# Local attention stages with the turned inputs ahead of a projection, a shifted last bias and a last feed-forward in free banks, and the key copy of the first attention in another place

## The chip, the cores and the metric

One core of a Trainium2 chip runs the whole kernel. The metric is the device time of one execution in microseconds (us), as the median of several runs. The engines are TensorE (PE; its weight loads are PEld), VectorE (DVE), ScalarE (ACT), GpSimd (POOL) and SyncE (SP), which issues the DMAs.

## The reference, cut to what matters

The input is x, 16 sequences of 256 tokens with 128 features, float32. Four layers follow one another, each on a normalised x and each with its result added to x:

```
attention a:  16 query heads, 4 key heads of 64; rotary; causal mask; softmax; @ Wo
local stack:  DEPTH = 2 layers, each on y = layernorm(x):
                h = shift_token(y)              # upper 64 features one token later
                q, k, v = split(h @ wqkv)       # 8 heads of 64, INNER = 512
                q, k = l2norm, scale, rotary_xpos
                y = y + local_attention(q, k, v) @ wo      # windows of 64 tokens
                h = layernorm(shift_token(y)) * lg + lb
                a, g = split(h @ w1 + b1)       # HID = 341 each
                y = y + (a * gelu(g)) @ w2 + b2
attention b:  16 heads of 8, tanh codes of queries and keys, mean values
local stack:  the same weights once more
```

## The kernel before

`build` runs `setup`, `attention_a`, `local_stack` ("l"), `attention_b`, `local_stack` ("m"). Each stage writes one program per engine by hand: helpers wait on counting semaphores, issue one operation and raise their own semaphore, and a loop at the end of each engine's program calls them in a fixed order. Nothing is planned by a scheduler; the order of the calls is the order on the engine.

**First attention.** PE loops over steps `i`, eight per sequence. `turn_keys` transposes the rotated keys of a sequence into PSUM bank `JOB` (L522), ACT's `turned_keys` (L661) copies them out as kT, and `turn_queries` (L522 too) may write the bank again only after that: it waits for `kT` where `m % 4 == 0`. ACT's loop calls, in this order, `turned_queries`, `exps(i - 1, 0)` (L681), `turned_in`, `turned_probs(i - 3)` (L691), `exps(i - 1, 1)`, `turned_keys`.

**Local stack.** y is held transposed (features by tokens) in `yT`, so that shifting by a token is an offset in the free dimension. A job `j` is one sequence in one layer (32 jobs), `m` a pair of them (`LAST` = 16), and `t` counts the steps of the outer loop (0 to 18). Step `t` projects and attends for pair `t`, finishes pair `t - 1`, runs the feed-forward of pair `t - 2` and returns pair `t - 3`. The eight PSUM banks are `SC` (0, 1: scores), `PT` (2: turned probabilities, turned inputs, variance, turned outputs), `PV` (3: weighted values and the output projection), `QK` (4, 5: projected queries and keys), `ONE` (6: values and turned queries or keys) and `FF` (7: everything of the feed-forward).

- `turn_in(b)` (PE, L920) transposes the normalised inputs of pair b into `PT`; it waits for `pT`, DVE's copy of the probabilities out of that bank (`turned_probs`, L1442). ACT (L1208) and DVE (L1380, `turned_in`) each copy one half of the features to `yT`. Both must have finished before PE's next `turn_probs` (L1027) writes the bank. It runs in steps 0 to 6. `turn_back(m)` (L1129) transposes the final `yfin` into `PT`, and DVE's `returned` (L1498) adds it to x and, in stack "l", takes the layer norm statistics (L417, L420). It runs in steps 11 to 18.
- `project(job(t, 0), 1)` (L937) fills `QK`; ACT squares it (L1220), DVE sums the squares (`sums`, L1415 and a small tensor_scalar at L1417) and rotates (`rotate`, L1395, L1399), POOL adds (`added`, L1568) and scales (`scaled`, L1577).
- `attended` (DVE, L1449) adds the output projection (PE L1061, bank `PV`) to `yT`; PE's `centre` (L1073) waits for it, and on `centre` hang the variance, the normalisation `hn` (L1457) and, on ACT, the next squares.
- Feed-forward: `widen` (L1097) writes one 512-column product after the other to bank `FF`, three for `gelu` (ACT, L1309) and three for `gate` (DVE, L1469), and each waits until the one before it has been read. `narrow` (L1110, L1114) writes `FF` too, `update` (DVE) reads it. In the last layer `update` is two operations of 64 partitions (L1487), because the bias tile `yb` made by POOL's `biased` (L1609, one operation of 128 x 257) is shifted and `yfin` is not.
- `keep_clock` (L411) issues matmuls of 512 columns whose result nobody reads.

In one PE step the order around the change is:

```
                    turn_keys(job(t - 1, 1), 0)
                    project(job(t, 0), 1)
                    if t >= 1:
                        turn_in(t + 1)
                    turn_back(t - 3)
                    turn_probs(job(t - 1, 0), 1, 0)
```

## Time and profile before

| | before |
|---|---|
| median of 3 runs | 2470.95 us (2470.7 to 2475.43) |
| the profiled execution | 2461.95 us, of which span 2460.2 us |
| PE busy | 2229.4 us (91%), granted clock 0.992 on average |
| DVE, ACT, POOL busy | 1855.6 (75%), 1532.3 (62%), 1299.8 us (53%) |
| DMA | 14.16 MB, mean 6 GB/s |

The stages lie at about 74 to 672 us (first attention), 672 to 1437 ("l"), 1437 to 1695 (attention b) and 1695 to 2460 us ("m"). A timeline row gives the start and the duration in us, engine, line, operation, output and input tiles with sizes, and in brackets how long the engine had been idle before it and what ended that. A duration with x4 covers four instructions, and it includes the tail of the last one, which overlaps with the next row.

### The profile page before, as it was taken

How to read it: one execution, taken by the hardware profiler on the slowest of the kernel's cores; microseconds unless marked ns; L12 is line 12 of the kernel's file. 1: busy time of each engine (PE TensorE's matmuls, PEld its weight loads, DVE VectorE, ACT ScalarE, POOL GpSimd, SP SyncE). 2: the span in 40 equal slices, each digit the busy share in tenths (PEclk: the TensorE clock that was granted, in tenths of full speed). 3: DMA queues.
4: the chain of work that ended last, by engine and by line, in shares of the span. 5: the costliest groups of instructions: out<-in, count | busy, mean ns of one | idle time of the engine just before them, and what ended most of it. 6: DMA issues, size and time to landing. Idle time of an engine off the chain costs nothing. (4 is left out here: it accounts for less than half of the span.)

```text
span 2460.2 us, 51505 instructions
## 1 busy us (share of the span) xinstructions
PE 2229.4 (91%) x18412; PEld 1309.9 (53%) x18412; DVE 1855.6 (75%) x4375; ACT 1532.3 (62%) x3710; POOL 1299.8 (53%) x1080
## 2 busy tenths in 40 slices
PE   1999999999979999999999879998899999999996
PEld 1565666656545555655555533333456565655553
DVE  6678777777678888888888625545888888887883
ACT  2566666666646666666666547773666666666663
POOL 0556566566556566665665400001666666666661
PEclk9999999999999999999999989999999999999999
DMA  4000000000000000000000000000000000000000
GB/s 143 1 2 1 1 1 1 2 1 1 1 1 1 2 2 1 2 1 2 2 1 2 1 1 1 1 1 1 1 2 2 1 2 2 1 6 10 6 6 13
DMA packets 14127, 14.16 MB, mean 6 GB/s; under 512 B 3194, under 2 KB 11572, under 8 KB 13876
## 3 DMA queue, kind: packets, MB, share of 16 engines
q1 hardware_dynamic: 13876, 10.87, 1.5%
q8 instruction: 150, 2.46, 0.4%
q14 instruction: 101, 0.83, 0.1%
HBM read 8.77 MB, written 2.10 MB: 4 GB/s over the span
## 5 line engine op out<-in xcount | busy, mean ns | idle before, releaser
L681 ACT ACTIVATE a_ex<-a_sc,a_neg_max 128x256 f32<-128x256 f32 x512 | 255.9, 502 | 129.9 <-DVE a_neg_max L765 129.8
L852 POOL TENSOR_TENSOR a_pr<-a_ex,a_inv 128x512 f32<-128x512 f32 x256 | 260.8, 1039 | 88.4 <-DVE a_inv L776 88.4
L1600 POOL TENSOR_TENSOR l_pr<-l_pr,l_inv 128x512 f32<-128x512 f32 x128 | 132.3, 1040 | 154.4 <-DVE l_inv L1433 154.3
L835 POOL TENSOR_TENSOR a_qk<-a_r 128x512 f32<-128x512 f32 x80 | 102.0, 1275 | 211.7 <-DVE a_r L742 211.7
L1600 POOL TENSOR_TENSOR m_pr<-m_pr,m_inv 128x512 f32<-128x512 f32 x128 | 132.3, 1039 | 147.4 <-DVE m_inv L1433 147.2
L765 DVE CUSTOM_DVE_ANT_0 a_sc<-a_ps,bias_a 128x256 f32<-128x256 f32 x512 | 193.1, 414 | 0.0
L1568 POOL TENSOR_TENSOR m_qk<-m_r 128x1024 f32<-128x1024 f32 x64 | 150.7, 2355 | 64.0 <-PE m_ps L977 40.8
L1568 POOL TENSOR_TENSOR l_qk<-l_r 128x1024 f32<-128x1024 f32 x64 | 150.8, 2355 | 62.6 <-PE l_ps L977 41.2
L1864 ACT ACTIVATE b_hidden<-b_ps,b_b 128x1024 f32<-128x1024 f32 x128 | 141.0, 1111 | 40.6 <-PE b_ps L1735 39.8
L1270 ACT ACTIVATE m_pr<-m_ps,m_neg_max 128x128 f32<-128x128 f32 x512 | 144.1, 377 | 7.9 <-DVE m_neg_max L1424 7.3
L1270 ACT ACTIVATE l_pr<-l_ps,l_neg_max 128x128 f32<-128x128 f32 x512 | 144.1, 377 | 7.9 <-DVE l_neg_max L1424 7.3
L1577 POOL TENSOR_TENSOR m_qk<-m_qk,m_rn 128x1024 f32<-128x1024 f32 x64 | 121.7, 1902 | 49.0 <-ACT m_rn L1233 46.5
L558 PE MATMUL a_ps<-a_kT,a_qT 64*128 64x256 f32 x1024 | 145.2, 402 | 0.1
L1577 POOL TENSOR_TENSOR l_qk<-l_qk,l_rn 128x1024 f32<-128x1024 f32 x64 | 121.7, 1902 | 42.5 <-ACT l_rn L1233 40.0
L570 PE MATMUL a_ps<-ident,a_pr 128*128 128x128 f32 x1024 | 140.1, 280 | 0.2
L570 PEld LDWEIGHTS a_ps<-ident,a_pr 128*128 128x128 f32 x1024 | 109.7, 141 | 43.6 <-issue 37.1
L740 DVE TENSOR_TENSOR a_r<-a_ps,rope_a 128x512 f32<-128x512 f32 (+1 forms) x96 | 57.5, 599 | 94.4 <-PE a_ps L517 89.8
L937 PE MATMUL l_ps<-wqkv_l,l_yT 128*128 128x512 f32 x256 | 123.4, 605 | 4.5 <-DVE l_r L1399 4.5
L937 PE MATMUL m_ps<-wqkv_l,m_yT 128*128 128x512 f32 x256 | 122.0, 599 | 4.5 <-DVE m_r L1399 4.5
L596 PE MATMUL a_ps<-a_pT,a_v 128*64 128x512 f32 x512 | 124.0, 605 | 0.8 <-ACT a_pT L691 0.8
L558 PEld LDWEIGHTS a_ps<-a_kT,a_qT 64*128 64x128 f32 x1024 | 88.1, 186 | 58.2 <-issue 41.4
L1097 PE MATMUL m_ps<-m_hn,w_l 128*128 128x512 f32 (+1 forms) x192 | 102.6, 616 | 6.0 <-DVE m_hn L1457 2.2
(276 smaller groups left out, 5837.2 us busy)
## 6 DMA issues: line engine op xcount, KB each, us to landing
out<-x SPq DMA_DIRECT2D x8, 256.0 KB, 2.3
wqkv_l<-in_L_ffn_wqkv SPq DMA_DIRECT2D x1, 1536.0 KB, 8.3
w_l<-in_L_ffn_w SPq DMA_DIRECT2D x1, 682.0 KB, 9.8
wqkv_a<-in_L_attn_a_Wq SPq DMA_DIRECT2D x1, 512.0 KB, 4.2
wo_l<-in_L_ffn_wo SPq DMA_DIRECT2D x1, 512.0 KB, 9.6
wo_a<-in_L_attn_a_Wo SPq DMA_DIRECT2D x4, 128.0 KB, 2.9
setup_signed<-const_signed_a SPq DMA_DIRECT2D x1, 256.0 KB, 2.7
setup_dist<-const_dist_a SPq DMA_DIRECT2D x1, 256.0 KB, 2.9
```

Source lines behind the costliest of these rows:

```text
L558: pe.matmul(ps[:, SC + 2 * (i % 2) + e, k * T:(k + 1) * T], qT[rows, t, j, :], kT[rows, b % 2, j // BLK, :], start=True, stop=True).then_i ...
L570: ins = pe.transpose(ps[:, PT + k, (2 * e + c) * P:(2 * e + c + 1) * P], pr[:, (2 * i + k) % 4, e, c * P:(c + 1) * P], w.ident[:])
L596: ins = pe.matmul(ps[64 * e:64 * e + 64, OUT, :], v[:, b % 2, c, 2 * blk + e, :], pT[:, g % 2, e, c].rearrange("p r q -> p (r q)"), start= ...
L681: nc.scalar.activation(ex[:, i % 2, k, e, :], sc[:, i % 2, k, e, :], ACT.Exp, bias=neg_max[:, i % 2, k, e:e + 1], scale=-1.0, accum_out=to ...
L765: nc.vector.tensor_tensor_reduce(out=sc[:, i % 2, k, e, :], in0=ps[:, SC + 2 * (i % 2) + e, k * T:(k + 1) * T], in1=w.bias_a[:, t, slot_he ...
L852: nc.gpsimd.tensor_tensor(pr[:, u % 4], ex[:, i % 2, k], inv[:, i % 2, k, :].unsqueeze(2).broadcast_to((P, 2, T)), ALU.mult).then_inc(s["p ...
L937: ins = pe.matmul(ps[:, QK + c, :], yT[:, seq(j), i * P:(i + 1) * P], w.wqkv_l[:, layer(j), INNER * c:INNER * (c + 1)], start=True, stop=True)
L1270: ins = nc.scalar.activation(pr[:, n % 2, e, c, :], ps[:, SC + e, c * P:(c + 1) * P], ACT.Exp, bias=neg_max[:, n % 2, e, c:c + 1])
L1568: nc.gpsimd.tensor_tensor(qk[:, n % 2, :], r1[:], r2[:], ALU.add).then_inc(s["added"], 1)
L1577: nc.gpsimd.tensor_tensor(by_head, by_head, rn[:, n % 2, :].unsqueeze(2).broadcast_to((P, 2 * HL, DH)), ALU.mult).then_inc(s["qkn"], 1)
L1600: nc.gpsimd.tensor_tensor(pr[:, n % 2, e], pr[:, n % 2, e], inv[:, n % 2, e, :].unsqueeze(2).broadcast_to((P, 4, P)), ALU.mult).then_inc(s ...
L1864: nc.scalar.activation(hidden[:, u % 4], ps[:, b:b + 2, :], ACT.Tanh, bias=w.b1_b[:, 0:1]).then_inc(s["hidden"], 1)
```

## The change

- **First attention:** ACT's `turned_keys` moves ahead of `turned_probs(i - 3)` and `exps(i - 1, 1)`.
- **Every local step:** PE issues `turn_in` and `turn_back` ahead of `project(job(t, 0), 1)`. DVE does `turned_in` and `returned` ahead of `sums(job(t, 0), 0)`, with `normalise_in` behind the sums, and `attended(job(t - 2, 1))` ahead of the last `maxima`.
- **Last layer:** POOL's bias is two operations of 64 partitions, the upper one from a token further on, with a wait of POOL on itself behind each; `update` is one operation of 128 x 256.
- **Last pair of each stack (m = 15):** the six products of `widen` go to six banks, so that `widen` waits for `hn` alone (`gate` now waits for `gelu` itself); the two of `narrow` go to `PV` and `SC`; six `keep_clock` matmuls are spread over step 17, on bank `ONE`.

```diff
@@ attention_a, ACT
                     turned_in(sequence_at(i, 6))
+                    turned_keys(sequence_at(i, 3))
                     turned_probs(i - 3)
                     exps(i - 1, 1)
-                    turned_keys(sequence_at(i, 3))
@@ local_stack
+        def wide_bank(m, part, c):
+            if m < LAST - 1:
+                return FF
+            return (QK + 1, ONE, FF)[c] if part == 0 else (SC, SC + 1, QK)[c]
+        narrow_bank = lambda m, at: FF if m < LAST - 1 else (PV, SC)[at]
@@ PE, widen and narrow
                         pe.wait_ge(s["hn"], m + 1)
-                        if c >= 1:
+                        if c >= 1 and m < LAST - 1:
                             pe.wait_ge(s["gelu"], HIDT * m + c)
+                    elif m == LAST - 1:
+                        pe.wait_ge(s["hn"], m + 1)
...
-                    else:
+                    elif m < LAST - 1:
                         pe.wait_ge(s["y_new"], j)
@@ PE, order of a step
                     variance(t - 2)
+                    if t == LAST + 1:
+                        keep_clock(pe, w, ps[:, ONE, :], 2)
...
                     widen(t - 2, 1, 0)
+                    if t == LAST + 1:
+                        keep_clock(pe, w, ps[:, ONE, :], 1)
...
                     turn_keys(job(t - 1, 1), 0)
+                    if t >= 1:
+                        turn_in(t + 1)
+                    turn_back(t - 3)
+                    if t == LAST + 1:
+                        keep_clock(pe, w, ps[:, ONE, :], 1)
                     project(job(t, 0), 1)
-                    if t >= 1:
-                        turn_in(t + 1)
-                    turn_back(t - 3)
...
                     narrow(t - 2, 0)
+                    if t == LAST + 1:
+                        keep_clock(pe, w, ps[:, ONE, :], 1)
...
                     narrow(t - 2, 1)
+                    if t == LAST + 1:
+                        keep_clock(pe, w, ps[:, ONE, :], 1)
@@ DVE, gate and update
+                    if m == LAST - 1:
+                        dve.wait_ge(s["gelu"], HIDT * m + c + 1)
...
-                    for half in range(2):
-                        rows = slice(64 * half, 64 * half + 64)
-                        ins = nc.vector.tensor_tensor(yfin[rows, at, :], ps[rows, FF, 0:T], yb[rows, at, half:T + half], ALU.add)
-                        if half == 0:
-                            st.did(ins)
-                    ins.then_inc(s["y_new"], 1)
+                    nc.vector.tensor_tensor(yfin[:, at, :], ps[:, narrow_bank(m, at), 0:T], yb[:, at, 0:T], ALU.add).then_inc(s["y_new"], 1)
@@ DVE, order of a step
+                    attended(job(t - 2, 1))
                     maxima(job(t - 1, 0), 1, 1)
-                    attended(job(t - 2, 1))
...
-                    sums(job(t, 0), 0)
                     if t >= 1:
                         turned_in(t + 1)
+                    returned(t - 3)
+                    sums(job(t, 0), 0)
                     normalise_in(t + 2)
-                    returned(t - 3)
@@ POOL, biased
+                    k = j - (DEPTH - 1) * QB
+                    nc.gpsimd.tensor_tensor(yb[0:HALF, j % 2, 0:T], yT[0:HALF, seq(j), 0:T], w.b2_l[0:HALF, layer(j), 0:T],
+                                            ALU.add).then_inc(s["y_bias_lo"], 1)
+                    pool.wait_ge(s["y_bias_lo"], k + 1)
+                    nc.gpsimd.tensor_tensor(yb[HALF:P, j % 2, 0:T], yT[HALF:P, seq(j), 1:T + 1], w.b2_l[HALF:P, layer(j), 1:T + 1],
+                                            ALU.add).then_inc(s["y_bias"], 1)
+                    pool.wait_ge(s["y_bias"], j + 1)
```

## Rows read from the trace of the kernel before

**Rows 1.** Stages "l", "m": length, busy time of PE, PEld, DVE, ACT, POOL, granted clock, DMA.

```profile
672.00:1437.00 765.00, 703.37 (x6396) 422.19 (x6396) 619.68 (x1087) 474.78 (x1099) 460.79 (x356) 0.99 0.01 1
1695.00:2461.00 766.00, 701.47 (x6396) 421.27 (x6396) 611.95 (x1024) 474.89 (x1099) 460.87 (x356) 0.99 0.01 4
```

**Rows 2.** Waits of PE, first attention: total us, times, longest.

```profile
PE a_ps L522 <- ACT a_kT L661: 19.1, 15, 1.6
```

**Rows 3.** Timeline of PE, first attention, where a sequence begins.

```profile
316.71 1.94 PE L596 MATMUL a_ps<-a_pT,a_v 128*64 128x512 f32 x8
319.95 0.63 PE L522 MATMUL a_ps<-ident,a_qk 128*128 128x128 f32 x4 [1.30 <-ACT a_kT L661]
```

**Rows 4.** Timeline of ACT, the same place.

```profile
317.79 0.56 ACT L691 COPY a_pT<-a_ps 128x512 f32<-128x512 f32 x1
...
319.25 0.56 ACT L661 COPY a_kT<-a_ps 128x512 f32<-128x512 f32 x1
```

**Rows 5.** Groups of instructions, PE, stage "m": busy us, mean ns, idle before.

```profile
L1027 PE MATMUL m_ps<-ident,m_pr 128*128 128x128 f32 x512 | 78.2, 275 | 16.3 <-DVE m_yT L1380 7.5 <-DVE x L1498 5.9 <-POOL m_pr L1600 1.2
L1073 PE MATMUL m_ps<-m_yT,centre 128*128 128x512 f32 x32 | 18.0, 644 | 11.9 <-DVE m_yT L1449 11.9
```

**Rows 6.** Timeline of PE, one step of "m" with turned inputs.

```profile
1862.64 1.13 PE L1073 MATMUL m_ps<-m_yT,centre 128*128 128x512 f32 x2 [0.28 <-DVE m_yT L1449]
...
1870.87 1.98 PE L937 MATMUL m_ps<-wqkv_l,m_yT 128*128 128x512 f32 x4
1872.69 0.60 PE L920 MATMUL m_ps<-ident,m_y 128*128 128x128 f32 x4
1874.43 0.63 PE L1027 MATMUL m_ps<-ident,m_pr 128*128 128x128 f32 x4 [1.14 <-DVE m_yT L1380]
```

**Rows 7.** Timeline of DVE, the same step.

```profile
1870.73 0.68 DVE L1442 COPY m_pT<-m_ps 128x512 f32<-128x512 f32 x1
...
1872.58 0.99 DVE L1417 TENSOR_SCALAR m_ss<-m_ss 128x16 f32<-128x16 f32 x1
1873.60 0.69 DVE L1380 COPY m_yT<-m_ps 64x512 f32<-64x512 f32 x1
```

**Rows 8.** Timeline of POOL, the same step.

```profile
1873.49 0.73 POOL L1609 TENSOR_TENSOR m_yb<-m_yT,b_l 128x257 f32<-128x257 f32 x1
```

**Rows 9.** Timeline of PE, one step of "m" with outputs.

```profile
2305.28 1.13 PE L1073 MATMUL m_ps<-m_yT,centre 128*128 128x512 f32 x2 [1.47 <-DVE m_yT L1449]
...
2313.51 1.98 PE L937 MATMUL m_ps<-wqkv_l,m_yT 128*128 128x512 f32 x4
...
2316.95 0.63 PE L1027 MATMUL m_ps<-ident,m_pr 128*128 128x128 f32 x4 [1.01 <-DVE x L1498]
```

**Rows 10.** Timeline of DVE, the same step.

```profile
2296.51 0.88 DVE L1487 TENSOR_TENSOR m_yfin<-m_ps,m_yb 64x256 f32<-64x256 f32 x2
...
2299.47 0.75 DVE L1417 TENSOR_SCALAR m_ss<-m_ss 128x16 f32<-128x16 f32 x1
...
2304.09 0.69 DVE L1424 TENSOR_REDUCE m_neg_max<-m_ps 128x4 f32<-128x512 f32 x1
2304.81 0.42 DVE L1449 TENSOR_TENSOR m_yT<-m_yT,m_ps 128x257 f32<-128x257 f32 x1
```

**Rows 11.** Timeline of POOL, the same step.

```profile
2299.46 0.73 POOL L1609 TENSOR_TENSOR m_yb<-m_yT,b_l 128x257 f32<-128x257 f32 x1
2300.35 0.61 POOL L1591 COPY m_v<-m_v 64x512 f32<-64x512 f32 x1 [0.16 <-POOL m_yb L1609]
```

**Rows 12.** Timeline of PE, the last feed-forward of "m".

```profile
2437.74 2.07 PE L1097 MATMUL m_ps<-m_hn,w_l 128*128 128x512 f32 x2 [2.23 <-DVE m_hn L1457]
...
2453.10 1.56 PE L1110 MATMUL m_ps<-m_gT,w_l 128*128 128x256 f32 x6 [0.97 <-DVE m_yfin L1487]
2455.64 0.66 PE L1129 MATMUL m_ps<-ident,m_yfin 128*128 128x128 f32 x4 [0.97 <-DVE m_yfin L1487]
```

**Rows 13.** A stretch of it, columns as in rows 1.

```profile
2438.00:2442.00 4.00, 3.98 (x8) 1.63 (x8) 0.69 (x1) 0.89 (x2) 0.00 (x0) 0.61 0.00 0
```

More of the change, by code:

```diff
@@ L870, in local_stack @@
                                    "qT_ps kT_ps qT kT scored n_max exps inverse probs pT_ps pT pv oT wo y_attn "
-                                   "centred sq2 var ln_var rstd hn wide gelu gated w2 y_bias y_new back x_done stored "
+                                   "centred sq2 var ln_var rstd hn wide gelu gated w2 y_bias y_bias_lo y_new back x_done stored "
                                    "ln_in rstd_in y_norm")
@@ L1096, in widen @@
                     lo, k = HID * part + P * c, CHUNKS[c]
-                    pe.matmul(ps[0:k, FF, :], w.w1_l[:, layer(2 * m), lo:lo + k], hn[:], start=True, stop=True).then_inc(s["wide"], 1)
+                    pe.matmul(ps[0:k, wide_bank(m, part, c), :], w.w1_l[:, layer(2 * m), lo:lo + k], hn[:], start=True, stop=True).then_inc(s["wide"], 1)
                 def narrow(m, at):
@@ L1109, in narrow @@
                         if last(j):
-                            ins = pe.matmul(ps[:, FF, 0:T], w.w2_l[0:k, layer(j), c, :], gT[0:k, c, at, 1:T + 1],
+                            ins = pe.matmul(ps[:, narrow_bank(m, at), 0:T], w.w2_l[0:k, layer(j), c, :], gT[0:k, c, at, 1:T + 1],
                                             start=(c == 0), stop=(c == HIDT - 1))
@@ L1308, in gelu @@
                         act.wait_ge(s["gated"], HIDT * (m - 1) + c + 1)
-                    nc.scalar.activation(gel[0:k, c, :], ps[0:k, FF, :], ACT.Gelu,
+                    nc.scalar.activation(gel[0:k, c, :], ps[0:k, wide_bank(m, 1, c), :], ACT.Gelu,
                                          bias=w.b1_l[0:k, layer(2 * m), 1, c:c + 1]).then_inc(s["gelu"], 1)
@@ L1468, in gate @@
                         dve.wait_ge(s["pads"], 1)
-                    nc.vector.scalar_tensor_tensor(out=gT[0:k, c, :, 1:T + 1], in0=ps[0:k, FF, :].rearrange("p (b k) -> p b k", b=2),
+                    nc.vector.scalar_tensor_tensor(out=gT[0:k, c, :, 1:T + 1], in0=ps[0:k, wide_bank(m, 0, c), :].rearrange("p (b k) -> p b k", b=2),
                                                    scalar=w.b1_l[0:k, layer(2 * m), 0, c:c + 1],
@@ L1608, in biased @@
                         pool.wait_ge(s["y_new"], j - 1)
-                    nc.gpsimd.tensor_tensor(yb[:, j % 2, :], yT[:, seq(j), 0:T + 1], w.b2_l[:, layer(j), :], ALU.add).then_inc(s["y_bias"], 1)
+                    if not last(j):
+                        nc.gpsimd.tensor_tensor(yb[:, j % 2, :], yT[:, seq(j), 0:T + 1], w.b2_l[:, layer(j), :], ALU.add).then_inc(s["y_bias"], 1)
+                        return
+                    k = j - (DEPTH - 1) * QB
[5 more added lines that the diff above has]
+                    pool.wait_ge(s["y_bias"], j + 1)
                 for t in range(LAST + 2):
```

## Prediction

> **What bounds the kernel now.** I read the stages by time first. Both local stacks are 765 to 766 us long with PE busy for 703 and 701 us at a granted clock of 0.99, DVE for 620 and 612, ACT for 475, POOL for 461 [rows 1]. The table above says the same of the whole. So PE is the bound, and what an edit is worth is the time that PE stands still. A move on DVE or ACT is worth nothing unless PE waits at its end. The two stacks run one program, so I work out "m" and count twice.
>
> PE's waits in the first attention have one large entry: L522, the transposes of the queries, waits for ACT's copy of the keys, 15 times, 19.1 us [rows 2]. In the groups of "m", the `turn_probs` of L1027 wait 7.5 us for `turned_in` on DVE and 5.9 us for `returned`, and `centre` waits 11.9 us for `attended` [rows 5]. In a step with turned inputs the two gaps are 0.28 and 1.14 us [rows 6], in a step with outputs 1.47 and 1.01 us [rows 9]. At the end of a stack PE is idle between any two products of the feed-forward [rows 12].
>
> **Part 1, key copy in the first attention.** L522 starts at 319.95 after a gap of 1.30 us, behind L596 which ended 318.65 [rows 3]. ACT begins the copy at 319.25; its place in the new order is that of L691, 317.79 [rows 4]. A copy of 0.56 us ends at 318.35, 0.3 us before PE could use it. The whole wait goes: 19.1 us. What is late next: `turned_probs` and one pair of `exps` come 0.56 us later on ACT, and DVE's inverses, POOL's products and PE's `turn_probs` of two steps later hang on them. If no slack covered it, 15 x 0.56 = 8.4 us would come back; no wait of PE on those engines stands beside the 19.1 us in size. Bounds 10.7 to 19.1; I take 19.1, since PE would arrive with 1.3 us of earlier time only at work whose inputs were made a step before.
>
> **Part 2, turned inputs ahead of the projection (steps 1 to 6).** Before: L937 at 1870.87, L920, a gap, L1027 at 1874.43, 3.56 us in all [rows 6]. After: `turn_in` must wait for the copy L1442 that empties bank `PT`, which ends 1870.73 + 0.68 = 1871.41 [rows 7]; with the 0.14 us between the end of L1380 (1874.29) and L1027 (1874.43) [rows 6, 7], PE starts at 1871.55. That is a new gap of 0.68 us, with the projection queued behind it. Then the transposes, 0.60 us less the 0.16 us tail that the L937 row shows (1.98 us long, the next row 1.82 later), so 0.44; then the projection 1.82. Sum 0.68 + 0.44 + 1.82 = 2.94, gain 0.62 us. The two copies out of `PT` (0.69 us on DVE, L1380 [rows 7]) now run under the projection. Six steps, two stacks: 7.4 us.
>
> Is DVE later for it? It idles until the transposes are done (about 1872.2), copies until 1872.9, and then sums (1.2 us, from the end of L1442 to L1417) and clamps. Before, the clamp L1417, on 16 numbers per partition, took 0.99 us [rows 7]. In the other step it took 0.75 us and ended at 2300.22, just after POOL's L1609 ended at 2300.19 [rows 10, 11]: it waits for POOL's operation. Now it falls at 1874.1, with L1609 on POOL until 1874.22 [rows 8], so it ends about 1874.3, and the normalisation starts where it did (1873.60 + 0.69 = 1874.29 before). The idle time is paid by the stall that goes. The squares on ACT come behind a `gelu` that itself waits for PE.
>
> **Part 3, turned outputs ahead of the projection (steps 11 to 15; 16 to 18 have no projection).** Before 2316.95 - 2313.51 = 3.44 us [rows 9], after 2.94 as above: 0.50 us x 5 x 2 = 5.0 us. In stack "l" the layer norm statistics now lie ahead of the sums as well; they lay behind them before, ahead of the same rotation, so DVE's total is the same. Parts 2 and 3 together: at most the old gaps, (7.5 + 5.9) x 2 = 26.8 us [rows 5]; at worst the new gap and the later projection (0.68 + 0.44 us in 22 steps) cost up to 24.6 us; I take the middle case, 12.4, because it is worked out by start times.
>
> **Part 4, `attended` and `update`.** In a step with outputs `attended` ends at 2304.81 + 0.42 = 2305.23 and `centre` starts at 2305.28; PE was free at 2303.81 [rows 9, 10]. Taken from in front of it: the maxima (0.72 us from start to start), and for each of two updates two halves of 0.88 us against one operation, which I price like `attended`, 0.42 us [rows 10]: 0.46 x 2. Together 1.64 us, so the new end is 2303.59 and the gap of 1.47 us closes with 0.2 us to spare. In the earlier steps 0.72 us stands against 0.28. The maxima are late by 0.4 us at most, behind ACT's square of `centre`, which comes first there. Of 11.9 us of idle time per stack [rows 5] I leave 0.6 for step 16, where PE's output projection is what is awaited: 11.3 x 2 = 22.6 us.
>
> The price is on POOL: one bias operation of 0.73 us [rows 11] becomes two of 64 partitions, each of the same 256 columns. The trace has no such pair; the bounds are half of 0.73 each (the work follows partitions) and 0.73 each plus a wait of 0.16 [rows 11]; L1591 takes 0.61 us on 64 partitions of 512 columns, so I take 0.65 and a wait, in all 0.8 us more, twice a step. POOL has 461 of 766 us of work [rows 1], so it hides there. It would not if L1417 on DVE, which asks while the first half runs, had to wait for the second too: 0.8 us on the way to `centre`, 0.6 after the spare, 12 times, 7 us. In the trace L1417 slips into the 0.16 us between L1609 and L1591 [rows 10, 11], and the first half leaves the same opening, so I count nothing. The Trainium skill, page "SBUF — State Buffer", section on two separate sides, says the port pair shared by VectorE and GpSimd is an exclusive lock for a whole instruction, and whoever starts first has it. By that rule the opening could also be lost; the trace agrees with the lock, and shows DVE winning.
>
> **Part 5, the last feed-forward.** From the first L1097 (2437.74) to `turn_back` (2455.64) it takes 17.90 us [rows 12]. The first pair took 2.07 us after a gap of 2.23, and the clock over the next 4 us was 0.61 [rows 12, 13]; a pair at full clock issues in 1.82 / 2 = 0.91 us [rows 6]. After: six pairs back to back, two `keep_clock` pairs and the transposes of pair 14: 8 x 0.91 + 0.44 = 7.7 us. Then 0.2 and a gate of 0.75 (estimate, from DVE's copies of 512 columns at 0.68 to 0.69 us [rows 7]): 8.7. Two `narrow` of 1.4 each less the tail [rows 12] with a `keep_clock` behind each: 4.6. In all 13.3, so 4.6 us gained; the second update ends inside the last `keep_clock`. The two `keep_clock` pairs ahead fill the gap of 2.23 us with 1.8 and delay nothing if the clock holds. Bounds 3 (clock at half for part of it) to 6 us. Two stacks: 9.2 us.
>
> **Sum.** 19.1 + 12.4 + 22.6 + 9.2 = 63.3 us. Against the profiled execution, 2461.95 - 63.3 = 2398.7. The median of the runs is 9.0 us above that execution; I subtract from the median: 2470.95 - 63.3 = 2407.7 us.
>
> **The rivals.**
> - *The forecast*, all parts within their terms: about 2407. Chance 0.64.
> - *POOL's second half holds DVE's clamp.* It speaks for it that L1417 is stretched to POOL's end wherever they meet [rows 10, 11]; against it, that it slipped in there. 7 us back: 2415. Chance 0.12.
> - *ACT gives back in the first attention.* The displaced exponentials show as a new wait of PE: 8.4 us back, 2416. Chance 0.10.
> - *The wait moves into the front of the projection.* The new gap before `turn_in` makes everything that hangs on `QK` late (squares, rotation, next projection). Parts 2 and 3 give nothing or cost: 12.4 us to 24 us back, 2420 to 2432. For it: rotation and projection follow within 0.1 us now. Against: ACT has the squares behind a `gelu`. Chance 0.09.
> - *The change does not do what it says*, since another releaser stands directly behind each of the four waits: within 0.2% of 2471. Only one releaser per gap is visible. Chance 0.02.
> - *Slower: the clock falls.* The new gap of 0.68 us comes in 22 steps. After the one long gap of 2.23 us PE ran at 0.61 for 4 us [rows 12, 13]; if each new gap did this, with 1.6 us lost, it would cost 34 us, and if the half clock (1.2 of 2.4 GHz) held for longer than 3 us of lost time in each of the 22 steps it would eat the 63 us and the kernel would be slower, 2480. Against it: gaps of 1.47 and 1.01 us stand in every output step now [rows 9], and the stack's clock is 0.99 [rows 1]. The Trainium skill ("TensorE: Matmul & The Clock Gate") also says idle stretches throttle the engine; the rows show which ones did. Chance 0.03.
>
> **How the numbers follow.** The time is that of the likeliest case, 2407. Downwards the range takes in more of the old gaps gone, a better tail, and an after that lies like the profiled run (2398.7, less 4): 2395. Upwards it takes in the second and third rivals together and the beginning of the fourth: 2424. A change under 0.2% (5 us) could not be told from none here. Faster 0.95, same 0.02, slower 0.03.
>
> **What the changed profile would show.** Step 1: the wait of L522 on a_kT gone, no new wait of PE on `exps` or `a_pr`. Steps 2 and 3: a gap of about 0.7 us before L920 and L1129, named L1442, and none before L1027; steps about 0.6 us shorter. Step 4: `centre` without idle time, L1417 not ending at the end of the second half of the bias. Step 5: from `hn` to the last `turn_back` about 13.3 us at a clock of 1.0. The forecast is wrong if the gaps come back under another name, above all L1417 or the squares in front of `centre`.

## The result, and the profile after

| | before | after |
|---|---|---|
| median in the runs made together | 2470.83 us (2470.7 to 2475.43, 4 runs) | 2387.23 us (2385.66 to 2389.12, 4 runs) |
| the profiled execution (span) | 2461.95 us (2460.2) | 2388.52 us (2386.5) |
| PE busy, granted clock | 2229.4 us (91%), 0.992 | 2222.8 us (93%), 0.994 |

The ratio is 0.9658 (interval 0.9641 to 0.9674): 3.4% faster. The forecast was 2407, range 2395 to 2424: right in sign and in the likeliest case, 20 us too slow and outside its own range. The profiled executions differ by 73.4 us, the medians by 83.6; the sum of the parts was 63.3.

The first lines of the profile's page and the two stacks of the changed kernel (columns as in [rows 1]):

```profile
span 2386.5 us, 51570 instructions
PE 2222.8 (93%) x18436; PEld 1312.7 (55%) x18436; DVE 1818.9 (76%) x4343; ACT 1528.9 (64%) x3710; POOL 1321.1 (55%) x1112
```

```profile
653.00:1391.00 738.00, 699.27 (x6409) 423.01 (x6409) 602.04 (x1072) 473.80 (x1100) 471.58 (x373) 0.99 0.01 1
1648.00:2387.00 739.00, 699.33 (x6408) 422.90 (x6407) 593.04 (x1008) 473.50 (x1099) 471.22 (x370) 0.99 0.01 4
```

Each stack is 27 us shorter, PE is busy for 2 to 4 us less in it, DVE for 18 to 19 us less and POOL for some 10 us more. So nearly all of the time came out of PE's idle time, as argued. In the first attention the wait of L522 on ACT is gone from PE's list; its longest entries are now those that stood behind it before:

```profile
PE a_ps L522 <- DVE a_r L742: 2.2, 2, 1.6
PE a_ps L522 <- POOL a_qk L835: 1.7, 1, 1.7
```

A step with turned inputs, PE and then DVE (answering to [rows 6, 7]; `turn_in` is L928 now, `project` L945, `turn_probs` L1035, the clamp L1437):

```profile
1820.84 0.63 PE L985 MATMUL m_ps<-ident,m_qk 128*128 128x128 f32 x4 [0.33 <-ACT m_qT L1272]
1822.02 0.63 PE L928 MATMUL m_ps<-ident,m_y 128*128 128x128 f32 x4 [0.56 <-DVE m_pT L1462]
1822.49 1.88 PE L945 MATMUL m_ps<-wqkv_l,m_yT 128*128 128x512 f32 x4
1824.21 0.60 PE L1035 MATMUL m_ps<-ident,m_pr 128*128 128x128 f32 x4
```

```profile
1821.19 0.68 DVE L1462 COPY m_pT<-m_ps 128x512 f32<-128x512 f32 x1
1822.69 0.69 DVE L1400 COPY m_yT<-m_ps 64x512 f32<-64x512 f32 x1 [0.81 <-PE m_ps L928]
1823.41 1.22 DVE L1435 TENSOR_REDUCE m_ss<-m_sq 128x16 f32<-128x1024 f32 x1
1824.67 0.17 DVE L1437 TENSOR_SCALAR m_ss<-m_ss 128x16 f32<-128x16 f32 x1
```

The forecast's new gap ahead of `turn_in` is there, 0.56 us for 0.68, and none ahead of `turn_probs`. A step with outputs, PE around `centre` (L1081), and POOL and DVE around the split bias (answering to [rows 9 to 11]):

```profile
2240.55 1.12 PE L957 MATMUL m_ps<-wqkv_l,m_yT 128*128 128x512 f32 x2
2241.51 1.02 PE L1081 MATMUL m_ps<-m_yT,centre 128*128 128x512 f32 x2
2242.37 1.10 PE L957 MATMUL m_ps<-wqkv_l,m_yT 128*128 128x512 f32 x2
```

```profile
2236.74 0.72 POOL L1630 TENSOR_TENSOR m_yb<-m_yT,b_l 64x256 f32<-64x256 f32 x1
2237.54 0.73 POOL L1633 TENSOR_TENSOR m_yb<-m_yT,b_l 64x256 f32<-64x256 f32 x1
```

```profile
2236.84 0.66 DVE L1437 TENSOR_SCALAR m_ss<-m_ss 128x16 f32<-128x16 f32 x1
2240.34 0.41 DVE L1507 TENSOR_TENSOR m_yfin<-m_ps,m_yb 128x256 f32<-128x256 f32 x1
2240.67 0.41 DVE L1469 TENSOR_TENSOR m_yT<-m_yT,m_ps 128x257 f32<-128x257 f32 x1
```

`centre` has no idle time. DVE's clamp is stretched to 0.66 us and ends at 2237.50, with POOL's first half at 2237.46 and ahead of the second at 2237.54. A half costs POOL what the whole did (0.73 [rows 11]). The tail of "m", PE (answering to [rows 12]; `widen` is L1107, `narrow` L1120, `turn_back` L1139, `keep_clock` L411):

```profile
2366.72 1.88 PE L411 MATMUL m_ps<-wqkv_l,ident 128*128 128x512 f32 x4
2369.11 1.12 PE L1107 MATMUL m_ps<-m_hn,w_l 128*128 128x512 f32 x2 [0.51 <-DVE m_hn L1477]
...
2372.23 4.46 PE L1107 MATMUL m_ps<-m_hn,w_l 128*128 128x512 f32 x10
2377.52 1.56 PE L1120 MATMUL m_ps<-m_gT,w_l 128*128 128x256 f32 x6 [0.84 <-DVE m_gT L1491]
```

From the first product (2369.11) to the last `turn_back` (it starts at 2381.95) it is 12.84 us against 17.90 [rows 12]; I had forecast 13.3.

I measured every trace in the same two ways from here on: the **step**, from one start of `centre` to the next, and the **tail**, from the last `centre` of a stack to PE's first instruction of the next stage, or to the end of the span. Steps without turns are called quiet. A view prints idle time from 0.15 us on; a shorter gap shows only in the start times.

| us | before | after |
|---|---|---|
| step with turned inputs / without turns / with outputs | 44.44 / 42.66 / 45.74 | 43.17 / 42.11 / 43.37 |
| start of "l", "m" to their first `centre` | 77.8, 78.45 | 78.55, 79.2 |
| tail of "l", "m" | 28.9, 27.6 | 21.6, 22.5 |

### The profile page after: what moved, and what is told of

It reads as the page before. It is cut to its first block and busy times, and to the rows that moved or that the text cites. A ratio compares the mean times of both kernels' runs of the same rounds, so it can differ in the third digit from the quotient of the medians.

```text
span 2386.5 us, 51570 instructions
## 1 busy us (share of the span) xinstructions
PE 2222.8 (93%) x18436; PEld 1312.7 (55%) x18436; DVE 1818.9 (76%) x4343; ACT 1528.9 (64%) x3710; POOL 1321.1 (55%) x1112
## 5 line engine op out<-in xcount | busy, mean ns | idle before, releaser
L945 PE MATMUL l_ps<-wqkv_l,l_yT 128*128 128x512 f32 x256 | 123.2, 604 | 5.2 <-DVE l_r L1419 5.2
L945 PE MATMUL m_ps<-wqkv_l,m_yT 128*128 128x512 f32 x256 | 122.6, 602 | 5.2 <-DVE m_r L1419 5.2
L1955 POOL TENSOR_TENSOR b_mix<-code_rows,mix_b 128x256 f32<-128x256 f32 x8 | 4.9, 612 | 186.3 <-PE b_ps L1797 166.3
```

Of the source, the lines that this page charges most:

```text
L945: ins = pe.matmul(ps[:, QK + c, :], yT[:, seq(j), i * P:(i + 1) * P], w.wqkv_l[:, layer(j), INNER * c:INNER * (c + 1)], start=True, stop=True)
```

## The experiments

Thirteen experiments, in four groups, each group on one chip with the kernel before beside it. A `keep_clock` matmul appears in the profile as a pair (x2), so the six of step 17 are six pairs. The ratio is that of the medians, with its 95% interval:

| run | this, us | runs | before beside it, us | ratio |
|---|---|---|---|---|
| before again | 2461.51 (2458.89 to 2476.39) | 10 | 2462.52 (2459.03 to 2476.06), 22 runs | 0.9994 (0.9972 to 1.0016) |
| key copy | 2448.07 (2446.05 to 2449.84) | 4 | the same | 0.9939 (0.9917 to 0.996) |
| turns | 2456.37 (2453.33 to 2462.7) | 10 | the same | 0.9968 (0.9951 to 0.9985) |
| attended | 2447.02 (2444.86 to 2457.63) | 7 | the same | 0.9943 (0.9922 to 0.9963) |
| banks | 2450.42 (2445.85 to 2450.87) | 4 | 2468.91 (2461.91 to 2470.49), 7 runs | 0.9925 (0.9908 to 0.9942) |
| banks and clock | 2450.97 (2447.85 to 2453.47) | 4 | the same | 0.9931 (0.9911 to 0.9952) |
| bias | 2442.4 (2441.16 to 2442.93) | 4 | the same | 0.9896 (0.9881 to 0.9911) |
| after + start clock | 2384.63 (2384.29 to 2390.41) | 4 | the same | 0.9669 (0.9651 to 0.9686) |
| ... without the last keeps | 2383.71 (2380.83 to 2385.83) | 4 | 2467.94 (2460.03 to 2475.79), 7 runs | 0.9666 (0.9642 to 0.9689) |
| ... with the turns inside the projection | 2383.87 (2381.9 to 2387.43) | 4 | the same | 0.9669 (0.9645 to 0.9693) |
| update alone | 2442.42 (2441.71 to 2445.74) | 4 | the same | 0.9903 (0.9876 to 0.9931) |
| ... both | 2381.46 (2378.58 to 2386.81) | 4 | the same | 0.966 (0.9634 to 0.9686) |
| keeps alone | 2461.44 (2458.61 to 2466.05) | 12 | 2466.63 (2459.25 to 2475.29), 17 runs | 0.9984 (0.997 to 0.9998) |

**The kernel before again**, no edit.

> The kernel before, unchanged, profiled once more. The change took 83.6 us off the median but 73.4 us off the one profiled execution of each kernel, and the earlier profiled execution of before lay 9 us under its own median. If that execution was a short one by chance (theory), a new trace has a span of about 2469 us and shows a place where it is longer, most likely the granted clock near a stage boundary. If profiling itself shortens it (rival), the new profiled execution again lies near 2462.

The two lists agree, ratio 0.9994, and the new traced execution took 2462.8 us, which the rival forecast. It doesn't lie under its list as the first one did, though (median 2461.5), so profiling is not the reason. Neither list is centred on 2470.8: the single runs reach from 2459 to 2476 us. That is more than most parts are worth, so medians alone won't settle them, and the parts are read from steps and tails.

**The key copy alone.**

```diff
+                    turned_keys(sequence_at(i, 3))
                     turned_probs(i - 3)
                     exps(i - 1, 1)
-                    turned_keys(sequence_at(i, 3))
```

> Only the key copy of the first attention is moved. By the start times 19.1 to 19.2 us go, all of it between 74 and 672 us, and the wait of the query transposes for the copied keys is gone. Rival: the exponentials that it displaces come back as a wait of PE, 8.4 us, so only 10.7 us go.

"l" begins at 651.4 us instead of 672.5, with 1.1 us of it ahead of the first attention, so 20.0 us are gained there; in the changed kernel 19.2 (653.3). From PE's first instruction of the attention to "l" it is 614.5 to 616.2 us in the nine traces with the old order and 595.1 to 596.5 in the six with the new one, 19.3 apart on average. The medians differ by 14.5 us only: this trace lost 4 us again in the tail of "l" (33.1 us, granted clock 0.50 over 1404 to 1421 us). So the 19.1 is confirmed for the first attention, and ACT gave nothing back there.

**The turns alone.** PE's `turn_in` and `turn_back` ahead of the projection, DVE's copies ahead of the sums.

```diff
+                    if t >= 1:
+                        turn_in(t + 1)
+                    turn_back(t - 3)
                     project(job(t, 0), 1)
...
-                    if t >= 1:
-                        turn_in(t + 1)
-                    turn_back(t - 3)
```

> Only the turned inputs and outputs go ahead of the projection (PE), and ahead of the sums (DVE). Theory of start times with the cost of a restart: 0.72 us less in steps 2 to 6, 0.63 in steps 11 to 15, and 0.7 us more in the first step of each stack: 13 us in all. Without the restart cost, as predicted before: 12.4 us, with nothing lost at the start. Rival: the new wait ahead of the projection delays the squares, 0 to 12 us slower than that.

Steps with turned inputs 43.72 us (-0.72), with outputs 45.10 (-0.64), the others unchanged, so the 0.72 and 0.63 expected here hold; in the prediction I had worked out 0.62 and 0.50. The start of a stack became 1.5 to 1.6 us longer, which the prediction had at nothing and the expectation at 0.7; the start-clock run below takes that up. Steps and starts together make 10.4 us, but the medians differ by 6.2: all ten runs of this version have a mean clock of 0.982 to 0.987, where those beside them reach 0.993, and in its trace the tail of "m" is 7.6 us longer than before (shown below).

**`attended` ahead of the last maxima, alone.**

```diff
+                    attended(job(t - 2, 1))
                     maxima(job(t - 1, 0), 1, 1)
-                    attended(job(t - 2, 1))
```

> Only the residual of the attention (attended) goes ahead of the last maxima, the updates stay in two halves. Theory A, a closed gap of PE gives back its length and 0.27 us more (0.16 us of tail that no longer overlaps, 0.11 us of a weight load in the open): quiet steps 0.55 us shorter, output steps 0.72 us shorter with a gap of 0.75 left; 9.8 us a stack, 19.6 in all. Theory B, it gives back its length alone: quiet steps 0.28 us shorter, 7.1 us a stack, 14.2 in all.

Steps with outputs took 45.01 us (-0.73), with 0.75 us of idle time left ahead of `centre`: there the gain is what DVE does not do first. Quiet steps took 42.11 (-0.55), although their gap was 0.28: theory A. A gap that is **closed** returns 0.27 us more than its length. The rows of the changed kernel above show where: from the start of L957 to the start of `centre` it is 0.96 us, the pair's own length less a tail of 0.16 us that now overlaps with the next instruction, and `centre` is followed after 0.86 us, where an isolated one took 0.97 ([rows 9] shows it at 1.13 us for 1.02, its first weight load starting together with it; in the changed kernel the load starts 0.37 us ahead). 0.16 + 0.11 = 0.27. The Trainium skill ("TensorE: Matmul & The Clock Gate", "Step-by-step: what each phase is for") says that the drain of one matmul overlaps the fill of the next when they follow directly; the trace agrees.

**Free banks for the last feed-forward**, first without and then with the six `keep_clock` pairs of step 17.

```diff
-                    pe.matmul(ps[0:k, FF, :], w.w1_l[...], hn[:], ...)
+                    pe.matmul(ps[0:k, wide_bank(m, part, c), :], w.w1_l[...], hn[:], ...)
```

> The kernel before with the last pair's products in free banks alone, none of the added keep_clock. Theory A (the banks carry the tail): the pairs of widen come without a wait between them, so from the last centre to the end of a stack it is 4 to 7 us shorter than before (27.6 to 28.9 us there, 22.6 and 21.6 in the changed kernel), about 10 us over both stacks, near 2453 us against 2462.5. Rival B (the keep_clock matmuls carry it): with fewer waits but still gaps of over 0.5 us and nothing in them, the granted clock falls in the tail as in the kernel before (0.61 over 4 us), products of 512 columns take up to twice as long, and a tail is shorter by 0 to 3 us: 2457 to 2462 us.

> The same with the six keep_clock matmuls of step 17 as well: part 5 of the change alone. Theory A: the tails are those of the changed kernel, 21.6 and 22.6 us from the last centre, less about 0 to 0.3 us, or 5 to 7 us shorter each: 10 to 12 us in all, 2450.5 to 2452.5 against 2462.5, and the last 20 us of both stacks at a granted clock of 0.98 or more. Theory B: the same time, but by 7 us or more below the run with the banks alone. Rival C (keep_clock is in the way): the six matmuls delay widen and narrow by the 6.0 us that they are busy for, and the run is not below the one with the banks alone.

The tails are 21.9 and 21.9 us with the banks alone, 21.7 and 22.8 with the pairs as well: the banks carry the gain. In the first trace the tails did run below full clock for a while, that of "l" the longest (ten products in 5.98 us for 4.46 with the pairs, 5.21 in "m"):

```profile
1415.32 5.98 PE L1107 MATMUL l_ps<-l_hn,w_l 128*128 128x512 f32 x10
1422.14 2.86 PE L1120 MATMUL l_ps<-l_gT,w_l 128*128 128x256 f32 x12 [0.84 <-DVE l_gT L1481]
```

This was not hidden. The wait of `narrow` for DVE's `gate` behind the products is 0.84 us with either clock, and the last `turn_back` starts 18.53 us behind the last `centre` in "l" against 17.38 in "m". The pairs hold the clock, but the two behind `narrow` hold back the last `turn_back` about as long: with them it starts 18.27 us behind the last `centre` in both stacks. So the tail of "l" is only 0.3 us longer without them, and that of "m" 0.9 us shorter. The medians lie 18.5 and 17.9 us below the one beside them, more than the 10 to 12 expected. Old tails average 29.8 us over ten (see below), which makes 15.7 us over both stacks.

**The split bias and the single update, alone.** The maxima stay ahead of `attended`.

```diff
-                    for half in range(2):
-                        rows = slice(64 * half, 64 * half + 64)
-                        ins = nc.vector.tensor_tensor(yfin[rows, at, :], ps[rows, FF, 0:T], yb[rows, at, half:T + half], ALU.add)
+                    nc.vector.tensor_tensor(yfin[:, at, :], ps[:, FF, 0:T], yb[:, at, 0:T], ALU.add)
```

> The kernel before with the bias written shifted by two POOL operations and one update on DVE per sequence; the maxima stay ahead of attended. Theory A: an update falls from 0.88 to 0.42 us, two a step, so the gap of centre in steps with outputs goes from 1.47 to 0.55 us and such a step from 45.74 to 44.8; with the update of the last pair -6 us per stack, about 2451 against 2462.5. POOL's halves cost 0.68 us each and nobody waits for them. Rival D (POOL's second half holds DVE's clamp): the small operation behind the sums ends with the second half, 0.7 to 0.8 us later, centre keeps 1.3 us of its gap, and the time stays within 2 us of 2462.5. Steps without outputs in the second layer's first part are lengthened by neither.

Steps with outputs came to 44.33 us, not 44.8. The gap of 1.47 us shrank to 0.07, the time from the end of the row before `centre` (2288.09, L949) to its start. It did not close: `centre` is still as long as an isolated one, and 0.97 us pass to the next row.

```profile
2288.16 1.13 PE L1073 MATMUL m_ps<-m_yT,centre 128*128 128x512 f32 x2
2289.13 1.02 PE L949 MATMUL m_ps<-wqkv_l,m_yT 128*128 128x512 f32 x2
```

Timelines of DVE and POOL in such a step:

```profile
2280.69 0.17 DVE L1417 TENSOR_SCALAR m_ss<-m_ss 128x16 f32<-128x16 f32 x1
2280.80 0.42 DVE L1485 TENSOR_TENSOR m_yfin<-m_ps,m_yb 128x256 f32<-128x256 f32 x1
2281.14 0.68 DVE L1432 TENSOR_REDUCE m_total<-m_pr 128x4 f32<-128x512 f32 x1
...
2283.27 0.66 DVE L1417 TENSOR_SCALAR m_ss<-m_ss 128x16 f32<-128x16 f32 x1
```

```profile
2283.18 0.72 POOL L1608 TENSOR_TENSOR m_yb<-m_yT,b_l 64x256 f32<-64x256 f32 x1
2283.97 0.73 POOL L1611 TENSOR_TENSOR m_yb<-m_yT,b_l 64x256 f32<-64x256 f32 x1
```

From the start of an update to the start of what follows it is 0.34 us. In the kernel before the halves begin at 2296.51 and take 0.88 us [rows 10], and the reduction begins 0.91 us after that start:

```profile
2297.42 0.69 DVE L1432 TENSOR_REDUCE m_total<-m_pr 128x4 f32<-128x512 f32 x1
```

So an update gives 0.57 us, not 0.46: an operation behind a half of partitions 64 to 127 starts 0.03 us after its end, one behind the whole 0.08 us before its end. The Trainium skill ("VectorE: DVE Perf Modes", "Two Vector instructions with no wait between them") states that an instruction whose operands start in another group of 32 partitions than the last ones did is held until all earlier ones have finished; the trace agrees. Two updates make 1.14 of the 1.41 us. Of the rest 0.22 is the clamp, which holds DVE for 0.57 us from start to start instead of 0.79, and 0.12 the maxima behind the second update, less 0.07 in other places. The clamp ended at 2283.93, between POOL's halves: the rival that the second half holds it fell.

**The single update, with POOL's bias as it was.**

> The kernel before with update as one operation of 128 partitions on DVE and POOL's bias left as it was, so the upper 64 features get the bias tile of the token before: the shift of the output by one token in those features is left out. Theory M (all of the 1.41 us per step that the bias version gained is DVE's, 0.57 us of start-to-start time per update and 0.12 us behind each): steps with outputs at 44.4 to 44.6 us and 2442 to 2446 us, as with the bias version (2442.4). Rival N (POOL's two halves with the opening between them freed DVE's small operation sooner, and that is where more than 0.46 us per update came from): steps at 44.8 us, gap of centre 0.5 us, 2450 us.

This kernel leaves out the shift of the last bias in the upper 64 features. Steps with outputs took 44.34 us and the whole 2442.42 us, as above. What was gained is DVE's; the two halves on POOL serve only the right placement of the bias and cost nothing here.

**The changed kernel with the clock kept in step 1.** In the changed kernel PE comes to step 1 sooner and waits there for DVE's rotation. The first fence has the row of the kernel before, the second that of the changed kernel, the third those of this run.

```diff
                     widen(t - 2, 0, 0)
+                    if t == 1:
+                        keep_clock(pe, w, ps[:, FF, :], 2)
                     project(job(t, 1), 0)
```

```profile
1749.22 1.96 PE L937 MATMUL m_ps<-wqkv_l,m_yT 128*128 128x512 f32 x4 [1.55 <-DVE m_r L1399]
```

```profile
1701.14 3.52 PE L945 MATMUL m_ps<-wqkv_l,m_yT 128*128 128x512 f32 x4 [2.24 <-DVE m_r L1419]
```

```profile
1696.69 1.98 PE L411 MATMUL m_ps<-wqkv_l,ident 128*128 128x512 f32 x4
1699.00 1.95 PE L945 MATMUL m_ps<-wqkv_l,m_yT 128*128 128x512 f32 x4 [0.33 <-DVE m_r L1421]
```

> The changed kernel with two more keep_clock matmul pairs in step 1, ahead of the projection that waits 2.24 us there and then takes 3.52 us (m) and 2.69 us (l) where it takes 1.88 at full clock. Theory E (the gap costs the clock): 1.88 us of the gap is filled, the projection takes 1.9 us, and the start of the stacks is 1.6 and 0.8 us shorter, 2.4 us in all: 2384.8 against 2387.2. Rival F (what follows is bound by DVE and POOL anyway, and the time comes back as a longer gap at the next wait, 1.28 us on m_pr): under 0.7 us gained, 2386.5 to 2387.5. Rival G: the added matmuls are in the way, 0.5 us or more slower.

Behind the idle 2.24 us the projection took 3.52 us for 1.9, that is at half clock (1.2 of 2.4 GHz) nearly to its end; in "l" it took 2.69, and 3.12 and 3.65 in the run with the turns alone. In the kernel before the gap at this place was 1.55 us and the projection took 1.96. So a shorter way to a wait elsewhere cost the turns some of their gain. From the second projection of step 1 (the one behind the turns) to the first `centre` it is 32.7 and 33.1 us in the changed kernel, and 31.6 in both stacks of this run and of the next one: the clock is worth 1.2 and 1.6 us, 2.7 together, near the 2.4 of theory E. The starts as a whole, 76.3 and 77.8 us instead of 78.55 and 79.2, and the span, 3.7 us shorter, say more than that: an earlier projection of "l", which the edit doesn't touch, happened to take 1.88 us for 3.28. The medians don't show the gain: the ratio is 0.9669, that of the changed kernel on its own chip 0.9658.

**Two versions on top of it:** without the two `keep_clock` pairs behind `narrow`, and with the turns issued between the two halves of the projection.

```diff
                     for c in range(2):
                         ins = pe.matmul(ps[:, QK + c, :], ...)
+                        if c == 0 and t is not None:
+                            turns(t)
```

> The kernel with the clock kept in step 1, without the two keep_clock pairs that stand behind narrow in step 17 (four stay). Theory H (they hold the last transposes): the run with free banks alone reached its last turn_back 17.39 us behind the last centre of m, the one with the keep_clock pairs 18.27, so 0.87 us per stack come back, 1.7 us in all: 2382.9 us against 2384.6. Rival I (they keep the clock up for what follows): the transposes and the start of attention b run at half clock, and the time is the same or up to 3 us longer: 2384.6 to 2387.6.

> The kernel with the clock kept in step 1, with turn_in and turn_back issued between the two halves of project(job(t, 0), 1), so that the first half, 0.91 us, fills the 0.56 us that PE waits for the copy of the probabilities. Theory J (that gap is PE's loss, as a bound engine's): the gap goes, 0.45 to 0.56 us in each of 11 steps and two stacks, steps at 42.6 and 42.85 instead of 43.17 and 43.37 us, 10 to 12 us in all: about 2373.5 against 2384.6. Rival K (DVE's copies out of PT end too late again): a new gap of 0.3 to 0.5 us ahead of the next turn_probs, and 0 to 3 us gained: 2381.5 to 2384.6. Rival L (the projection ends at another time and the squares, the sums or centre are late): slower, 2385 to 2392.

> The turns between the halves of the projection and the last two keep_clock pairs left out, both together. If both theories (J and H) hold and add up: 2372 us. If the split gives nothing and the pairs do: 2383. If the transposes at the end lose the clock: 0 to 3 us above the split alone.

The tails without the pairs are 20.7 and 21.6 us, 1 us shorter each, as expected. The split gave 0.07 us per step with turned inputs, and 0.02 ("l") and 0.37 us ("m") with outputs, not 0.5, and the two together were nowhere near the 2372 us of the full theories. Its PE and DVE rows:

```profile
1822.48 1.13 PE L947 MATMUL m_ps<-wqkv_l,m_yT 128*128 128x512 f32 x2
1823.44 0.60 PE L928 MATMUL m_ps<-ident,m_y 128*128 128x128 f32 x4
1823.88 1.02 PE L947 MATMUL m_ps<-wqkv_l,m_yT 128*128 128x512 f32 x2
1825.04 0.63 PE L1044 MATMUL m_ps<-ident,m_pr 128*128 128x128 f32 x4
...
1831.26 1.96 PE L947 MATMUL m_ps<-wqkv_l,m_yT 128*128 128x512 f32 x4
```

```profile
1824.08 0.69 DVE L1408 COPY m_yT<-m_ps 64x512 f32<-64x512 f32 x1 [1.06 <-PE m_ps L928]
...
1829.83 1.28 DVE L1427 TENSOR_TENSOR m_r<-m_ps,rot_l 128x512 f32<-128x512 f32 x2
```

The gap of 0.56 us is gone, but DVE's copy comes 0.25 us later in the step (2.10 us after L994 began, 1.85 before the split), the sums and the rotation behind it too, and the next projection starts at 1831.26, just behind the end of the rotation at 1831.11. Here the chain on DVE sets the pace; PE and DVE are within some tenths of a microsecond of each other. Both edits together have the lowest median of all, 2381.46 us, ratio 0.966 (0.9634 to 0.9686), but their runs overlap with those of the other two versions, and the changed kernel ran on another chip, with the same ratio to the kernel before there. What the traces show is the length of the stacks: 735.1 and 734.2 us for 737.6 and 738.8, so 7 us less, of which 2.9 in the steps, 2.0 in the tails and the rest in the starts.

**Only the six `keep_clock` pairs, in the kernel before.**

> The kernel before with nothing but the six keep_clock pairs of step 17; its products still go one by one through bank FF. Theory O (the last feed-forward sometimes runs at half clock from end to end, 35.3 us of tail in one trace against 27.6 in another, and that is why 22 runs of the kernel before lie between 2459 and 2476 us): the pair in front of the first product holds the clock in every run, both tails are 26 to 29 us, no run is above 2465 us or below a mean clock of 0.988, and the median is 2458 to 2462 against 2462 to 2469 of the kernel before beside it. Rival P (the clock is lost elsewhere, in attention b above all, whose length was 255.5 to 262.7 us in the traces): the runs spread over 2460 to 2476 us as before.

None of 12 runs is above 2466.05 us or below a mean clock of 0.991, while 9 of the 17 runs beside it lie between 2466.6 and 2475.3, at clocks of 0.982 to 0.989. So the longer runs of the kernel before lose their time where the pairs stand, in the tails. None of those longer runs was itself traced, but the run with the turns alone had such a tail in its trace; its last feed-forward of "m" on PE, and the clock of 30 us of it:

```profile
2425.79 2.07 PE L1097 MATMUL m_ps<-m_hn,w_l 128*128 128x512 f32 x2 [2.22 <-DVE m_hn L1457]
...
2437.31 2.08 PE L1097 MATMUL m_ps<-m_hn,w_l 128*128 128x512 f32 x2 [0.84 <-DVE m_gT L1469]
...
2443.07 2.93 PE L1110 MATMUL m_ps<-m_gT,w_l 128*128 128x256 f32 x6 [0.84 <-DVE m_gT L1469]
```

```profile
2424.00:2454.00 30.00, 20.07 (x32) 8.02 (x32) 6.06 (x10) 5.55 (x7) 0.00 (x0) 0.52 0.04 12
```

The same instructions took 1.13 and 1.56 us in the trace of before, where the clock came back after the first two products. The tail was 35.2 us instead of 27.6. Over the ten tails of traces that have the old feed-forward and update and no added `keep_clock` the length goes from 26.5 to 35.2 us (mean 29.8); over the fourteen with free banks from 20.6 to 22.8. The pairs don't exclude a fall wholly where the waits stay: in their own trace the clock of "l" fell from its fourth product on (30.0 us).

## Why the prediction was right and where it was wrong

| term, us | forecast | measured in the profiled executions |
|---|---|---|
| part 1, key copy | 19.1 | 19.2 |
| parts 2 and 3, turns | 12.4 | 13.6 (per stack 5 x 0.72 + 5 x 0.64) |
| part 4, `centre` | 22.6 | 29.4 (the rest of the steps' 43.0) |
| part 5, the tails | 9.2 | 12.4 (7.3 in "l", 5.1 in "m") |
| start of a stack | not seen | -1.5 |
| attention b | none | 0.6 |
| sum | 63.3 | 73.7 |

- **Part 1** held to 0.1 us, and so did its argument on ACT's slack.
- **Parts 2 and 3** held in mechanism: the predicted new gap is there, 0.12 us shorter than forecast. The steps gave more than forecast and step 1 lost 1.5 us (see the clock rival); with both it is 12.1 us for 12.4. That closeness is luck: two errors cancel.
- **Part 4 is the term that was mis-sized.** I took the idle time ahead of `centre`, 11.9 us per stack, as the most that could come back. The idle time was not the whole price of the gap: 0.27 us went with each one, in 14 or 15 steps per stack, 4 us a stack and 8 in all (all but about 1 us of which shows in the 29.4). I had counted that tail at the transposes and forgotten it at `centre`. The updates were also worth more, 1.41 us a step instead of 0.92; that changed nothing in the sum, since 1.64 already closed the gap. In "l" `attended` alone gives 8.9 us and the update alone 8.3, with the turns' 6.7 that is 23.9; together they give 21.3. The gap can be closed only once: 1.47 + 0.27 + 0.64 for the turns is 2.38 us, and the steps with outputs became 2.37 shorter.
- **The POOL rival** (0.12) fell: in all six traces that have the halves the clamp that meets the first one ends 0.03 to 0.08 us after it. My price for a half, 0.65 us, was too low; at 0.72 it costs as much as the whole, and POOL hid that.
- **The rival of a wait in front of the projection** (0.09) did not come about in the changed kernel. In the split version DVE's copy, sums and rotation did come late, and of the 0.5 us per step only 0.02 to 0.37 came back.
- **The clock rival** (0.03) was wrong for the new gaps: they are 0.56 us long and left the clock alone. It was right in one place that I had not looked at, step 1, where the existing wait grew from 1.55 to 2.24 us: 1.5 us lost over both stacks.
- **Part 5** was the term with the wrong base. I priced the tail of "m" in one trace, in which the clock had come back after two products, and doubled it; in the same trace that of "l" was 1.3 us longer. Over ten tails the mean is 29.8 us, over the two of the changed kernel 22.1: 7.7 us per stack, 15.4 in all for 9.2.
- **The base of the sum.** I subtracted from the median, 2470.95, and kept the 9 us between it and the profiled execution as if they would stay. The 53 runs of the kernel before that were made beside the experiments have a median of 2464.7 us; the 24 above 2467 us all have a mean clock of 0.989 or less. With the clock kept in the tails the upper group is absent, so the change most likely removes what parts the median from the profiled execution; this is argued, as none of the four runs at 2470.7 us and above was traced. The step of the prediction that failed here is the last one of "Sum", which let those 9 us stand; "How the numbers follow" admitted the other reading only as the lower end, without the terms' own upward error.

The miss adds up: 10.1 us of terms (73.4 - 63.3), 9.0 of base, 1.3 by which the changed kernel's median lies below its own profiled execution, less 0.6 of rounding: 19.8 us.

**Open.** All eight runs with the single update but the old feed-forward stood at 0.991 to 0.992, without any guard on the clock, while all ten with the turns alone and all four with the key copy alone stood at 0.982 to 0.989. Whether each of these edits moves the clock of the tails, and by what, was not tried. Attention b, which the change doesn't touch, was 255.5 to 262.7 us long over the traces, the longest with stretches at 0.83; what remains of the spread of the last five versions is of that size.

## What to carry to other kernels

Price a wait of the bound engine by its length plus what its isolation costs the neighbours (here 0.27 us), and compare periods from one landmark to the next, not only idle sums. When a median and its profiled execution differ by more than a part is worth, ask first which stretch makes the difference and whether the change touches it. Each wait that shrinks lets the engine come sooner to the next one; look for existing waits that grow by it, since they can cost clock as well as time, as the one from 1.55 to 2.24 us did here.

## What the runs showed of the hardware that was not expected

- PE: idle for 2.24 us and then half clock, 3.52 us for a projection of 1.9; idle for 1.55 us at the same place, and 1.96 us. Matmuls of 1.98 us put into the longer gap brought the projection back to 1.95.
- PE: a pair of 512 columns with a wait right before it costs 0.27 us more than the wait: 0.16 of tail and 0.11 of a weight load that starts only with it.
- A last feed-forward with gaps of 0.8 to 1.0 us stayed at a clock of 0.52 for 30 us (the run with the turns alone); in the trace of before the same instructions were back at 1.00 about 4 us after the first product.
- POOL: an operation on 64 partitions x 256 takes 0.72 us, the one on 128 x 257 took 0.73.
- DVE: a small operation of 0.17 us takes 0.66 when it starts beside POOL's operation, and it ends 0.03 us after the first of two that are 0.08 us apart, not after the second.
- DVE: an operation behind one on partitions 64 to 127 starts 0.03 us after its end, behind one on all 128 it starts 0.08 us before its end.
